# 313 spare bf16 products on TensorE ahead of 69 steps of a four-layer transformer kernel

## What was changed

A table gives 69 steps of TensorE a number of spare products, 313 in all, 156 of them in steps of layer 3. Each is 128 x 128 (stationary) by 128 x 256 (moving) in bf16, reads a constant tile, and writes the first 256 columns of the step's own bank, after the wait for the bank and before the waits for the step's inputs. The step then overwrites the bank. The wait for the constant tile is moved to the start of TensorE's program.

```diff
--- before.py
+++ after.py
@@ -124,6 +124,20 @@
 
 
 STEPS = {engine: schedule(turns) for engine, turns in TURNS_BY_ENGINE.items()}
+SPARE = {
+    (0, 0, "K", 0): 3, (2, 0, "CQ", 0): 4, (0, 0, "Q", 0): 1, (1, 0, "XT", 0): 1, (0, 0, "KT", 0): 1, (1, 0, "K", 0): 1,
+    (2, 1, "E", 1): 2, (2, 1, "E", 2): 1, (2, 1, "E", 3): 3, (1, 0, "QT", 0): 14, (0, 0, "XU", 0): 1, (1, 0, "Y0", 0): 2,
+    (0, 0, "O", 0): 4, (1, 0, "XU", 0): 21, (1, 0, "O", 0): 8, (0, 1, "XT", 0): 2, (0, 1, "Q", 0): 3, (0, 1, "S", 0): 3,
+    (1, 1, "K", 0): 1, (1, 1, "Q", 0): 2, (0, 1, "PV", 0): 1, (0, 1, "T", 2): 1, (0, 1, "PV", 2): 2, (1, 1, "T", 0): 1,
+    (1, 1, "T", 1): 2, (0, 1, "O", 0): 3, (1, 1, "T", 2): 1, (2, 2, "E", 3): 7, (1, 1, "T", 3): 4, (0, 2, "S", 2): 1,
+    (0, 2, "T", 1): 5, (0, 2, "PV", 0): 3, (0, 2, "T", 3): 5, (0, 2, "PV", 2): 1, (2, 3, "W", 1): 3, (0, 2, "YT", 0): 12,
+    (0, 2, "O", 0): 1, (1, 2, "K", 0): 8, (0, 2, "M1", 0): 5, (1, 2, "T", 1): 3, (1, 2, "PV", 0): 1, (1, 2, "M1", 0): 9,
+    (0, 3, "SCV", 0): 1, (0, 3, "T", 0): 16, (0, 3, "S", 2): 1, (0, 3, "PV", 0): 21, (0, 3, "T", 2): 2,
+    (1, 3, "SCV", 0): 3, (1, 3, "Q", 0): 9, (1, 3, "T", 0): 15, (0, 3, "YT", 0): 3, (1, 3, "T", 1): 6, (0, 3, "SCO", 0): 3,
+    (1, 3, "T", 3): 2, (1, 3, "PV", 2): 5, (1, 3, "YT", 0): 17, (0, 3, "XU", 0): 4, (0, 3, "F1", 2): 10,
+    (1, 3, "XU", 0): 5, (0, 3, "F1", 3): 4, (1, 3, "F1", 0): 3, (0, 3, "HT", 0): 5, (1, 3, "F1", 2): 4, (0, 3, "HT", 1): 6,
+    (0, 3, "F2", 0): 2, (1, 3, "HT", 1): 4, (1, 3, "F2", 0): 1, (0, 3, "F2", 1): 3, (1, 3, "F2", 1): 1,
+}
 NO_BANK = {"LN", "LN2", "LX", "LX2", "SILU", "KN", "QN", "YQ", "HQ", "STORE", "ROWS", "LOAD", "RAW", "CLAMP", "CAST"}
 OWN_BANK = {"T": "T", "PV": "Y", "F2": "T"}
 
@@ -221,6 +235,7 @@
         bk_masked = {l: sb(f"bk_masked{l}", [P, KT, UH]) for l in range(1, LAYERS)}
         k_scale = {l: sb(f"k_scale{l}", [P, UH]) for l in range(1, LAYERS)}
         ones = sb("ones", [P, P])
+        ones_b = ones[:, :].bitcast(BF16)
         act_warm = sb("act_warm", [P, 1])
         norm_read = sb("norm_read", [1, 1])
         minus_half = sb("minus_half", [P, TT])
@@ -467,9 +482,15 @@
                         ins = nc.tensor.matmul(o, a, b, start=(k == 0), stop=(k == len(moving) - 1))
                     return ins
 
+                def spare(s, l, stage, i):
+
+                    for _ in range(SPARE.get((s, l, stage, i), 0)):
+                        nc.tensor.matmul(bank(s, l, stage, i)[:, 0:2 * P], ones_b[:, 0:P], ones_b, start=True, stop=True)
+
+                pe.wait_ge(consts_set, 1)
+
                 def prep(l, stage, i):
                     if stage == "NORM":
-                        pe.wait_ge(consts_set, 1)
                         pe.wait_ge(norm_loaded, 16)
                         ins = nc.tensor.matmul(bank(PREP, l, stage)[:, :], ones[96:97, :], norm_row, start=True, stop=True)
                     elif stage == "CQ":
@@ -504,8 +524,10 @@
                     if stage == "S":
                         for u in (JOINT * i, JOINT * i + 1):
                             wait_free(pe, s, l, stage, u)
+                        spare(s, l, stage, JOINT * i)
                     elif stage != "M2" and not (stage == "PV" and i % JOINT):
                         wait_free(pe, s, l, stage, i)
+                        spare(s, l, stage, i)
                     if s == PREP:
                         prep(l, stage, i)
                         continue
```

## What the kernel has to compute

```python
def reference(x, cond_1024, ...):              # x: 64 x 64 x 256 f32, cond: 64 x 256
    x = _L0(x, cond, ...)   # layer norm, linear attention (softmax of q and of k), modulated norm, SiLU, output product
    x = _L1(x, cond, ...)   # modulated norm, softmax attention of 16 heads, gated; modulated norm, 256->1024 GELU 1024->256, gated
    x = _L2(x, cond, ...)   # as L1, with norm gains and biases
    x = _L3(x, cond, ...)   # as L1, RMS norm, every product "bitlinear":
    return x

def bitlinear(x, w, b):
    return act_quant(x) @ weight_quant(w).T + b   # 8-bit steps of activations by row, ternary weights
```

## Where the time went without the edit

| | before |
|---|---|
| device time, median of 3 (lowest to highest) | 280.99 us (280.46 to 283.48) |
| the profiled execution, device time | 282.05 us |
| its span on the slowest core (core 6; others from 271.2) | 280.3 us |
| PE busy (share of the span) | 231.6 us (83%), 1676 products |
| DVE busy | 180.1 us (64%) |
| ACT busy | 125.4 us (45%) |
| POOL busy | 55.1 us (20%) |
| mean granted TensorE clock, core 6 (all cores) | 0.872 (0.861 to 0.896) |

### Profiler output for the unedited kernel

One profiled execution on the slowest core, in us unless ns is written; L12 is line 12 of the kernel. 1 busy time (PEld: TensorE's weight loads), 2 busy tenths in 40 slices (PEclk: granted clock), 3 DMA queues, 4 the chain that ended last, 5 costly groups with the idle time before them and its releaser, 6 DMA issues.

```text
span 280.3 us, 4464 instructions; the slowest of 8 cores (271.2 to 280.3 us)
## 1 busy us (share of the span) xinstructions
PE 231.6 (83%) x1676; PEld 173.2 (62%) x1676; DVE 180.1 (64%) x405; ACT 125.4 (45%) x210; POOL 55.1 (20%) x60
## 2 busy tenths in 40 slices
PE   2799958577999899999786889998885978965863
PEld 0558426455767488887664666887764756851442
DVE  4686954957368804524596766578569458489992
ACT  2142030107465342227775387643389353524651
POOL 4312032323000371220003111124102300124000
PEclk9999995979799999999895999999996555665699
DMA  3974477459900004999406000180006100000011
GB/s 102 238 259 80 64 106 217 148 119 264 292 5 2 1 12 72 254 272 318 182 0 214 11 4 0 32 249 33 0 0 105 48 2 0 2 0 1 0 36 41
DMA packets 7623, 26.55 MB, mean 95 GB/s; under 512 B 1257, under 2 KB 2161, under 8 KB 6266
## 3 DMA queue, kind: packets, MB, share of 16 engines
q1 hardware_dynamic: 7506, 26.06, 34.5%
q0 software_dynamic: 96, 0.20, 0.5%
HBM read 25.47 MB, written 0.79 MB: 94 GB/s over the span
## 4 chain that ended last, share of the span: by engine, by line
PE 32%; issue 20%; DMA 16%; DVE 13%; ACT 7%; POOL 7%; SPq 4%; ACTq 0%; DVEq 0%; POOLq 0%
DMA region<-in_raw 8%; PE bankY L467 7%; PE bankD L467 6%; PE bankS L639 4%; DMA w<-mods 4%; PE bankY L610 3%; PE bankT L600 3%; PE bankS L591 2%; POOL mod_rows L837 2%; PE bankT L467 2%; DMA mods<-mod_rows 2%; DMA xs<-in_x 2%; DVE xm L927 2%; POOL xs L898 2%; DVE abs_sum L993 2%
## 5 line engine op out<-in xcount | busy, mean ns | idle before, releaser
L890 POOL TENSOR_TENSOR rstd<-var_eps,minus_half 128x2 f32<-128x2 f32 x16 | 12.7, 794 | 116.7 <-DVE var_eps L1027 115.5
L639 PE MATMUL bankS<-w,k_heads 128*128 128x256 f32 x128 | 31.1, 388 | 0.0
L639 PEld LDWEIGHTS bankS<-w,k_heads 128*128 128x128 f32 x128 | 24.3, 195 | 3.5 <-issue 0.3
L898 POOL TENSOR_TENSOR xs<-xs,mod 128x512 f32<-128x512 f32 x14 | 19.6, 1398 | 29.1 <-DVE xm L939 15.3
L600 PE MATMUL bankT<-squares,probs 128*128 128x128 f32 x96 | 19.0, 331 | 7.4 <-ACT probs_t L781 3.6
L600 PEld LDWEIGHTS bankT<-squares,probs 128*128 128x128 f32 x96 | 13.3, 169 | 11.8 <-issue 6.2
L773 ACT ACTIVATE probs<-probs 128x512 f32<-128x512 f32 x24 | 14.7, 627 | 11.7 <-DVE probs L1148 11.5
L781 ACT COPY probs_t<-bankT 128x512 f32<-128x512 f32 x24 | 13.9, 578 | 13.0 <-PE bankT L600 12.9
L610 PEld LDWEIGHTS bankY<-v_heads,probs_t 128*64 128x64 f32 x384 | 15.4, 159 | 6.4 <-issue 5.4
L467 PE MATMUL bankD<-w_att,x_t 128*128 128x256 f32 x64 | 17.9, 429 | 0.7 <-issue 0.7
L610 PE MATMUL bankY<-v_heads,probs_t 128*64 128x34 f32 x384 | 18.0, 245 | 0.2
(11 more groups left out here) (194 smaller groups left out, 477.2 us busy)
## 6 DMA issues: line engine op xcount, KB each, us to landing
mod<-mods SPq DMA_DIRECT2D x12, 512.0 KB, 6.2
w<-in_w SPq DMA_DIRECT2D x4, 1024.0 KB, 12.3
region<-in_raw SPq DMA_DIRECT2D x4, 1024.0 KB, 14.7
region<-in_w_mod SPq DMA_DIRECT2D x2, 1536.0 KB, 13.9
w_att<-in_w_att SPq DMA_DIRECT2D x6, 256.0 KB, 7.8
w_att<-in_w_att SPq DMA_DIRECT2D x2, 768.0 KB, 11.8
w<-mods SPq DMA_DIRECT2D x8, 128.0 KB, 10.6
xs<-in_x SPq DMA_DIRECT2D x2, 256.0 KB, 4.2
```

Of the source, the lines that this page charges most:

```text
L639: ins = nc.tensor.matmul(banks[s, "S"][:, t * D:(t + 1) * D], hid[s][:, i % 2, j * GT + t * P:j * GT + (t + 1) * P], w2[l][:, f, :], start ...
L890: signal(nc.gpsimd.tensor_tensor(rstd[s][:, :], var_eps[s][:, :], minus_half[:, :], ALU.pow), rstd_ready[s], n)
L898: signal(nc.gpsimd.tensor_tensor(xs[s][:, :, :], xs[s][:, :, :], mod[s][h][:, 3:4, :].to_broadcast([P, TT, D]), ALU.add), bias_added[s], b ...
```

## On the chip

Faster: a run takes 4.2% less time than it did.

| | before | after |
|---|---|---|
| device time, median of 4 (lowest to highest) | 281.82 us (280.46 to 283.48) | 270.8 us (268.52 to 287.6) |
| ratio | | 0.958, 95% interval 0.952 to 0.964 |
| profiled execution, its span | 282.05 us, 280.3 us | 268.52 us, 266.7 us |
| PE busy | 231.6 us | 236.5 us |
| mean granted clock of the 8 cores | 0.875 | 0.993 |

In one of the four runs of the changed kernel, 287.6 us, two cores of one die stood at a clock of 0.889; the ratios in this text leave such disturbed runs out, here that one beside 268.52, 269.87 and 271.72 us.

A forecast was written before the change was run, and what follows sets the result against it. TensorE was taken to set much of the time, its clock mostly at 0.50 in the last 85 us. The sum was 281 - 9 - 3 + 3 = 272 us, 8 times in 10 between 265 and 281 us.

The forecast's parts named there:

- How the clock was to be held: Gaps ahead of softmax and norm steps: spare products keep TensorE busy, holding the clock at 1.00 for most of the tail.
- Tail: Last 85 us: about 25 us of half-speed PE pieces on the chain save 12 us, VectorE takes part back, 9 us gained.
- Low stretches before the tail: Low-clock stretches before 160 us, such as 70 to 80 us at 0.85 with PE busy throughout, give about 3 us.
- Spare products on the path: Spare products still running when a step's inputs arrive cost about 3 us.
- the clock falls all the same, 294 us: Layer 3: 156 spare products take 33 us at half speed, gaps about 20, 13 us on path; slower by over 1%: 0.12.

## Afterwards

### Why the prediction was right, and which term was mis-sized

**The main cause of the measured 4.2% is TensorE's clock.** The mean granted clock of the 8 cores rose from 0.875 to 0.993. On the slowest core before, all but some 3 us between 213 and 264 us ran at 0.50 (1.2 GHz); now that stretch is at 1.00 (2.4 GHz). With the same 313 products in the same places but over one of 128 rows, the engine was as occupied, the clock was 0.813 and the kernel took 318.06 us; with 16 columns for 256 the clock was 0.880 and the ratio 1.002. The time goes with the clock, and the clock with the array's work, not with the instructions or the delays.

**How the clock was to be held.** The prediction said that the spare products would keep the engine busy through its gaps and so hold the clock. The clock was held, but being busy is not what did it: from 220 to 230 us the engine was busy for 9.14 us of 10 at 0.50 before and for 9.23 us at 1.00 after, and with one-row products it was busy for 10.00 us of 10 at 0.50. The prediction gave no weight to rows and columns; that the change's products had all 128 rows and 256 columns, and so held the clock, was luck as far as its reasoning goes.

**Tail, forecast at 9 us: 8.45 us.** The prediction reckoned that 25 us of half-speed products on the chain of waits would shrink by 12 us and that DVE would take back 3. It read TensorE's part of the chain, 37 us or 44%, from a list that breaks off; all its pieces there come to 43.6 us, 51%. Take as a mark the first product that spreads layer 3's value scales on stream 0, some 198 us in. From there to the end the kernel went from 79.55 to 71.1 us, and the spare products of layer 3 alone gave the very same 71.1 us. The products on the chain that ran at 0.50 behind the mark were 28.5 us before (median of the 8 cores) and none after. The chain shows the hand-over: over the last 86 us before and the last 77 us after, PE's pieces went from 43.6 to 27.0 us and DVE's, the softmax's passes ahead, from 18.9 to 30.8 us.

**Low stretches before the tail, forecast at 3 us: 3.65 us, with the cost of the spare products there already off.** With the spare products of layers 0 to 2 alone that mark came at 193.8 us instead of 197.65, and the ratio was 0.986. Before the change the clock had stood at 0.50 for 24 us on the way to the mark, after it for 3 us.

**Spare products on the path, forecast to cost 3 us, and the sum.** 9 + 3 less the cost of 3 made 9 us; measured were 8.45 + 3.65 = 12.1 us, net of whatever the spare products cost. So the sum was 3 us short, and either the cost was smaller than 3 us or the gain from the clock larger than 12 us. No run parts the two; the trace speaks for a cost near the forecast, and so for a gain that was set too low, most of all before the mark. The chain of waits of the changed kernel's slowest core counts about 9.6 us of spare products (its groups of them added up). That is more than they cost, as a spare product that ends last in front of a step often stands beside another wait that would have ended at almost the same time. The longest group on the chain, the 17 products ahead of the transposes of stream 1's attention output, shows it. PE, and DVE over the same time:

```profile
234.12 2.03 PE L488 MATMUL bankY<-ones 128*128 128x256 bf16 x17 [1.00 <-DVE xm L1182]
235.99 0.60 PE L556 MATMUL bankY<-squares,xm 128*128 128x128 f32 x4
```

```profile
234.10 0.69 DVE L957 TENSOR_REDUCE q_max<-xm 128x2 f32<-128x512 f32 x1
234.82 0.17 DVE L958 TENSOR_SCALAR q_step<-q_max 128x2 f32<-128x2 f32 x1
235.03 0.17 DVE L959 RECIPROCAL q_scale<-q_step 128x2 f32<-128x2 f32 x1
235.23 0.62 DVE L961 TENSOR_SCALAR xm<-xm,q_scale 128x256 f32<-128x256 f32 x2
```

The spare products run from 234.12 to about 235.99 us. The transposes also need the rounded rows, whose last DVE pass ends at 235.23 + 0.62 = 235.85 us. The 2 us of spare work delay the step by 0.1 to 0.2 us. It is not so everywhere. Seven spare products stand between two groups that make modulation rows from the same two tiles, so that the second group's inputs were there before the first began:

```profile
91.27 1.88 PE L482 MATMUL bankT<-region,silu_t 128*8 128x512 f32 x4
93.09 0.94 PE L488 MATMUL bankT<-ones 128*128 128x256 bf16 x7
93.96 1.03 PE L482 MATMUL bankT<-region,silu_t 128*8 128x256 f32 x4
```

These seven delay the step by their whole 93.96 - 93.09 = 0.87 us, and the chain runs through them. An estimate from such rows, for every group on that core's chain the start of the step less the time at which its last input or its bank was there, gives 3 to 5 us in all, some 1 us of it behind the mark. The one-row run says too that the cost is not nothing: it had as much time at 0.50 on the way to the mark as the kernel before, 24 us, and reached the mark 8 us later. Taking out 31 products that the chain counted with 4.1 us left the time to the mark at 194.4 us against 194.0, but the clock then stood at 0.50 for 7 us there and not for 3, so that run does not measure the cost.

**The other side, "the clock falls all the same, 294 us".** It didn't happen here, but the one-row run is just that case, and 294 was too low: 318.06 us. The prediction let the clock fall as before and added only what of the spare products' 33 us found no gap. In the run the clock fell further than before, to 0.813 against 0.875, and behind the mark it stood at 0.50 for 90 us and not for 48, so the kernel's own products slowed with the spare ones. That part came to 24.8 us, and the part before the mark, with as much time at 0.50 as before the change, added 8 us more.

### What to carry to other kernels

Where a stretch has TensorE on the chain of waits and a granted clock of 0.50, its gaps can be filled with spare products over the full array and of full width, which write a bank about to be overwritten. Their numbers should end about when the step's other input is due: 17 of them that did so cost 0.1 to 0.2 us, seven ahead of a step whose inputs were there cost 0.87 us. What it is worth is at most half of the low-clock PE time on the chain (here 28.5 us behind the mark), less what the next engine takes back (8.45 us were left). Judge it by the clock line and not by PE's busy share, and don't let the filling be narrow: spare work over one row did not hold the clock, ran at half speed itself and delayed the steps (318 us for 281). Read a chain of waits with care after such a change, since a filler that ends last can hide the wait beside it.

### What the runs showed of the hardware

- An engine occupied for 10.00 us of 10, window after window, still ran at 0.50 when part of its products used one row of the array; with the same products over 128 rows it held 1.00 at 9.23 us of 10 (220 to 230 us).
- One-row products in the gaps didn't just fail to hold the clock: it stood at 0.50 for 90 us in the tail against 48 us with the gaps left empty, and its mean was 0.813 against 0.875. Why it was lower than with the gaps empty was not looked into.
- The clock's dips are local. Filling layer 3 left the dips before 160 us as they were, and the reverse, and the two gains added (3.1% and 1.4% against 4.2%).
- Spare products of 128 columns let the clock stand at 0.50 for 10 us before the mark and 15 us behind it, those of 256 for 3 and 0 us; the mark was reached as early (193.75 against 194.0 us), and the ratios, 0.961 and 0.958, are the same within their intervals.
- 313 products of 16 columns, with their weight loads, cost nothing measurable (ratio 1.002, 0.996 to 1.007).
